# An f16 remainder on GpSimd and DMA issues on SyncE in a two-layer pre-activation convolution

## What was changed

The remainder of the 28 chunks moves from VectorE to GpSimd. The spills (`save`), the loads of filtered rows (`load_d`) and the restores move from ScalarE's program to SyncE's; ScalarE keeps its half of the loads of x. A restore still waits for the mix of its own chunk, but stands in SyncE's program in front of the store of two chunks earlier. Spills go out two chunks at a time. Results use four buffers in every phase, two in `gt` and two in `work`, which also holds `dt_`.

```diff
+        work = sb("work", [P, 4, 2, W])      # dt_ = work[0:HH]
+        def result(j):
+            if j % 4 < 2:
+                return gt[:, j % 2]
+            return work[:, 2 * (j % 2):2 * (j % 2) + 2].rearrange("p a b w -> p (a b) w")
...
 # SyncE
             def phase(n, mix, conv, stats):
...
+                if mix:
+                    for j in range(2):
+                        restore(n, j)
                 for j in range(CH):
+                    if mix and j + 2 < CH:
+                        restore(n, j + 2)
                     if mix:
                         store(n, j)
+                        if j % DG == 0 and j // DG + 2 < CH // DG:
+                            load_d(j // DG + 2)
...
                     if stats and j + ahead + 1 < CH:
                         load_stats(sp, m + 1, j + ahead + 1, both)
+                    if conv and j == CH - 1:
+                        save(m, j - 1, 1)
+                        save(m, j, 1)
+                    elif conv and j and j % 2 == 0:
+                        save(m, j - 2, 2)
...
+                for u in range(4):
+                    sp.wait_ge(d_out[u], 1 + (n + 1) * 16 * QS)
+                for q in range(2):
+                    load_d(q)
...
 # GpSimd
+            def rest(m, c):
+                big = m * CH + c
+                pool.wait_ge(conv_top, big + 1)
+                pool.wait_ge(zh_done, big + 1)
+                pool.wait_ge(z32_done, big + 1)
+                nc.gpsimd.tensor_tensor(zl[:, ring(c), 1:W + 1], z32[:, c % 2], zh[:, ring(c), 1:W + 1],
+                                        ALU.subtract).then_inc(zl_done, 1)
...
+                for j in range(CH):
+                    if conv and j + 3 < CH:
+                        rest(m, j + 3)
...
 # ScalarE
                 def gelu(j):
-                    restore(n, j)
+                    act.wait_ge(mix_done, n * CH + j + 1)
...
-                    if last(n) and j >= 2:
-                        act.wait_ge(o_out[j % 4], 1 + 32 * (OU * n + j // 4))
-                    else:
-                        act.wait_ge(o_out[(j + 2) % 4], 1 + 32 * (OU * n + (j - 2) // 4 + 1))
+                    act.wait_ge(o_out[j % 4], 1 + 32 * (OU * n + j // 4))
...
-                    if conv and j:
-                        save(m, j - 1)
...
-                        if j % DG == 0 and j // DG + 2 < CH // DG:
-                            load_d(j // DG + 2)
...
 # VectorE
-                        if j + 3 < CH:
-                            rest(m, j + 3)
```

More of the change, by code:

```diff
@@ L73, in conv_preact_kernel @@
         pa = sb("pa", [HH, 4, 2, W])
-        dt_ = sb("dwt", [HH, 4, 2, W])
+        work = sb("work", [P, 4, 2, W])
         wt = sb("wt", [P, 2, 9, C], F16)
@@ L100, in conv_preact_kernel @@
         GATE, GATE2 = 30, 31
+        dt_ = work[0:HH]
         def flat(ap):
@@ L113, in vsum @@
         def vsum(c):
-            home = (gt[:], dt_[:])[c // (SPLIT // 2)]
+            home = (gt[:], work[:])[c // (SPLIT // 2)]
             return home.rearrange("p a b w -> p (a b) w")[:, c % (SPLIT // 2), :]
@@ L225, in store, with save, load_d, restore @@
                     r = HH * h + BL * j
-                    sp.dma_start(out[n][:, r:r + BL, :], result(n, j)[half]).then_inc(o_out[j % 4], 16)
+                    sp.dma_start(out[n][:, r:r + BL, :], result(j)[half]).then_inc(o_out[j % 4], 16)
+            def save(m, c, k):
+                sp.wait_ge(evac_done, m * CH + c + k + EV0)
+                for h in range(2):
+                    r = HH * h + BL * c
+                    sp.dma_start(s_dram[:, r:r + BL * k, :], x1[C * h:C * h + SPLIT, BL * c:BL * (c + k), :]
+                                 ).then_inc(saved, 16)
+            def load_d(q):
+                k = DG * BL
+                for h in range(2):
+                    r = HH * h + k * q
+                    sp.dma_start(x1[C * h:C * h + SPLIT, k * q:k * q + k, :], d_dram[:, r:r + k, :]
+                                 ).then_inc(d_in[q], 16)
+            def restore(n, j):
+                sp.wait_ge(mix_done, n * CH + j + 1)
+                if j >= 4:
+                    sp.wait_ge(sum_done, n * CH + j - 2)
+                for h in range(2):
+                    r = HH * h + BL * j
+                    sp.dma_start(x1[C * h:C * h + SPLIT, BL * j:BL * j + BL, :], s_dram[:, r:r + BL, :]
+                                 ).then_inc(r_in[j % 4], 16)
             def load_edge(m, h):
@@ L309, in between @@
                         load_stats(sp, n + 2, k, both)
-                    for u in (2, 3):
+                    for u in (0, 1):
                         sp.wait_ge(o_out[u], 1 + 32 * OU * n)
@@ L313, in between @@
                         load_stats(sp, n + 2, k, both)
-                sp.wait_ge(saved, (n + 1) * 32 * CH)
+                sp.wait_ge(saved, (n + 1) * 16 * (CH + 2))
                 def load_plane(c):
@@ L336, in power @@
                 nc.gpsimd.tensor_tensor(col(r0), col(ve), col(PW), ALU.pow).then_inc(done, 1)
+            def rest(m, c):
[5 more added lines that the diff above has]
+                                        ALU.subtract).then_inc(zl_done, 1)
             power(g1_step, 5, VE, R0, g1_pow)
+            rest(0, 0)
+            rest(0, 1)
+            rest(0, 2)
             def phase(n, mix, conv, stats):
-                if stats:
-                    power(g1_step, G1_STEPS * (n + 2) + 5, VE, R0, g1_pow)
+                m = n + 1
+                for j in range(CH):
+                    if conv and j + 3 < CH:
+                        rest(m, j + 3)
+                    if stats and j == CH - 4:
+                        power(g1_step, G1_STEPS * (n + 2) + 5, VE, R0, g1_pow)
+                    if stats and j + 3 >= CH:
+                        rest(m + 1, j + 3 - CH)
             def between(n, conv, stats):
@@ L377, in _ @@
             norm(0, 2)
[L379 to L400, removed]
             def phase(n, mix, conv, stats):
@@ L405, in gelu @@
                 def gelu(j):
-                    restore(n, j)
+                    act.wait_ge(mix_done, n * CH + j + 1)
                     if stats and j < 2:
                         act.wait_ge(stat_used, (m + 1) * CH + SB + 3)
-                    if last(n) and j >= 2:
-                        act.wait_ge(o_out[j % 4], 1 + 32 * (OU * n + j // 4))
-                    else:
-                        act.wait_ge(o_out[(j + 2) % 4], 1 + 32 * (OU * n + (j - 2) // 4 + 1))
-                    g, b = result(n, j), mix_bank(n, j)
+                    act.wait_ge(o_out[j % 4], 1 + 32 * (OU * n + j // 4))
+                    g, b = result(j), mix_bank(n, j)
                     nc.scalar.activation(flat(g[:, 0:2]), ps[:, b, 0:N], ACT.Gelu, bias=col(BU), scale=1.0)
@@ L438, in phase @@
                     if mix:
-                        if j % DG == 0 and j // DG + 2 < CH // DG:
-                            load_d(j // DG + 2)
                         if j + 1 < CH:
                             gelu(j + 1)
-                if conv:
-                    save(m, CH - 1)
             def between(n, conv, stats):
@@ L473, in between @@
                     store_plane(c)
[L474 to L477, removed]
             images(act, phase, between)
@@ L774, in gn1 @@
                     assert done[0] == G1_STEPS
[L776 to L782, removed]
             def rest_edge(m, h):
@@ L792, in _ @@
                 gn1(0, stage)
-            rest(0, 0)
             rest_edge(0, 1)
-            rest(0, 1)
-            rest(0, 2)
             for k in range(SA0):
@@ L806, in add @@
                     dve.wait_ge(r_in[j % 4], 32 * (OU * n + j // 4 + 1))
-                    dve_.scalar_tensor_tensor(result(n, j), result(n, j), col(B0), x1[:, BL * j:BL * j + BL, :],
+                    dve_.scalar_tensor_tensor(result(j), result(j), col(B0), x1[:, BL * j:BL * j + BL, :],
                                               ALU.add, ALU.add).then_inc(sum_done, 1)
@@ L835, in phase @@
                         x1_stats(j)
-                        if j + 3 < CH:
-                            rest(m, j + 3)
[L838 to L841, removed]
+                        if stats and j + 3 == CH:
+                            rest_edge(m + 1, 1)
                         if j == 4:
@@ L906, in between @@
                         chunk_stats(n + 2, k)
+                for u in (2, 3):
+                    dve.wait_ge(o_out[u], 1 + 32 * OU * n)
                 for c in range(SPLIT):
```

## The computation

```python
# layer 0: 3x3 convolution, 64 -> 64 channels
x = x + conv3x3(_gn(x), weight * masks, bias * mask)
# layer 1
z = _gn(x)
x1, x2 = z[:, :16], z[:, 16:]
x1 = dwconv(x1, w_1xk, b_1xk)          # depthwise, 1 x 31
x1 = dwconv(x1, w_kx1, b_kx1)          # depthwise, 31 x 1
y = einsum('bchw,oc->bohw', concat(x1, x2), w1) + b1
x = x + gelu(y)
```

## Baseline

| What | us |
|---|---|
| median of 3 runs | 4190.51 (4181.2 to 4199.32) |
| the profiled execution's own time | 4200.12 |
| its span | 4197.9 |
| TensorE (PE) busy | 3417.4 (81%) |
| VectorE (DVE) busy | 3131.0 (75%) |
| ScalarE (ACT) busy | 2186.4 (52%) |
| GpSimd (POOL) busy | 17.8 (0%) |
| DMA queue q1, share of 16 engines' span | 51.5% |
| DMA queue q10, share of 16 engines' span | 30.4% |
| `xs<-in_x` on SPq, issue to landing, median | 5.0 |
| `x<-s_dw_out` on ACTq, issue to landing, median | 6.0 |

### Its profile

One profiled execution on the slowest core, in us unless ns is written; L12 is line 12 of the kernel. 1 busy time (PEld: TensorE's weight loads), 2 busy tenths in 40 slices (PEclk: granted clock), 3 DMA queues, 4 the chain that ended last, 5 costly groups with the idle time before them and its releaser, 6 DMA issues.

```text
span 4197.9 us, 150687 instructions
## 1 busy us (share of the span) xinstructions
PE 3417.4 (81%) x60162; PEld 2528.2 (60%) x60162; DVE 3131.0 (75%) x4937; ACT 2186.4 (52%) x2845; POOL 17.8 (0%) x36
## 2 busy tenths in 40 slices
PE   1897969879797887969879698787978879699885
PEld 1665656656566565656656566565656656567572
DVE  6777959778595876959779596786959769587773
ACT  1335636455463655646456464555636556465555
POOL 0000000000000000000000000000000000000000
PEclk9999989999898999989989899998989989899996
DMA  8859889797897979879788897978879798796767
GB/s 211 214 133 231 216 201 244 206 226 211 209 237 192 246 188 232 227 195 248 199 226 215 201 244 202 230 205 217 234 185 252 187 228 226 194 249 175 187 167 213
DMA packets 414663, 892.52 MB, mean 213 GB/s; under 512 B 85317, under 2 KB 209349, under 8 KB 410309
## 3 DMA queue, kind: packets, MB, share of 16 engines
q1 hardware_dynamic: 252580, 574.98, 51.5%
q10 hardware_dynamic: 161312, 307.08, 30.4%
HBM read 569.77 MB, written 311.95 MB: 210 GB/s over the span
## 4 chain that ended last, share of the span: by engine, by line
issue 90%; DMA 3%; PE 2%; DVE 1%; ACTq 1%; ACT 1%; SPq 1%; POOL 0%; POOLq 0%; DVEq 0%
DMA x<-s_x_split 1%; PE ps L549 1%; DMA gt<-in_x 1%; ACTq L399 1%; PE ps L641 1%; PE ps L643 0%; PE ps L571 0%; ACT gt L416 0%; SPq L238 0%; DMA out_y<-xs 0%; DVE st L678 0%; DMA s_dw_out<-dwt 0%; DMA x<-s_dw_out 0%; DVE x L818 0%; POOL v L336 0%
## 5 line engine op out<-in xcount | busy, mean ns | idle before, releaser
L549 PE MATMUL ps<-zh,wt 64*64 64x448 f16 (+1 forms) x34560 | 1861.9, 342 | 128.0 <-DVE x L818 71.1
L549 PEld LDWEIGHTS ps<-zh,wt 64*64 64x64 f16 x34560 | 1241.7, 108 | 649.5 <-issue 356.2
L549 PE MATMUL ps<-zl,wt 64*64 64x448 f16 (+1 forms) x17280 | 1088.7, 340 | 3.7 <-issue 3.7
L807 DVE SCALAR_TENSOR_TENSOR gt<-gt,v,x 128x896 f32<-128x896 f32 x434 | 498.1, 1148 | 436.0 <-ACT gt L416 235.0
L571 PE MATMUL ps<-x,w1n 64*64 64x448 f32 x3584 | 489.8, 610 | 379.7 <-ACT gt L416 220.7
L549 PEld LDWEIGHTS ps<-zl,wt 64*64 64x64 f16 x17280 | 655.3, 108 | 170.8 <-issue 10.6
L414 ACT ACTIVATE gt<-ps,v 128x448 f32<-128x448 f32 x434 | 275.4, 635 | 872.2 <-issue 408.7
L818 DVE SCALAR_TENSOR_TENSOR x<-ps,v,xt 64x448 f32<-64x448 f32 x896 | 612.2, 683 | 13.3
L357 ACT ACTIVATE zh<-xt,v 128x896 f16<-128x896 f32 x448 | 509.3, 1137 | 214.2 <-PE ps L549 128.9
L416 ACT ACTIVATE gt<-ps,v 64x448 f32<-64x448 f32 x868 | 546.3, 629 | 11.1
L826 DVE BATCH_NORM_STATS2 st<-x 128x6 f32<-128x448 f32 x896 | 516.5, 618 | 15.5
(11 more groups left out here) (95 smaller groups left out, 1397.9 us busy)
## 6 DMA issues: line engine op xcount, KB each, us to landing
out_y<-gt SPq DMA_DIRECT2D x868, 224.0 KB, 3.4
xs<-in_x SPq DMA_DIRECT2D x692, 224.0 KB, 5.0
xt<-in_x SPq DMA_DIRECT2D x454, 224.0 KB, 4.0
xt<-in_x ACTq DMA_DIRECT2D x442, 224.0 KB, 5.0
s_x_split<-x ACTq DMA_DIRECT2D x896, 56.0 KB, 3.7
zt<-s_x_split SPq DMA_DIRECT2D x256, 196.0 KB, 6.0
s_dw_out<-dwt ACTq DMA_DIRECT2D x256, 196.0 KB, 2.8
x<-s_dw_out ACTq DMA_DIRECT2D x224, 224.0 KB, 6.0
```

The costliest lines, as they stand in the source:

```text
L549: ins = nc.tensor.matmul(ps[tile_of(h, g), conv_bank(c) + g, e * W:(e + nr) * W], wt[halves[h], hl, 3 * ky + kx, :], zz[halves[h], row:row ...
L807: dve_.scalar_tensor_tensor(result(n, j), result(n, j), col(B0), x1[:, BL * j:BL * j + BL, :], ALU.add, ALU.add).then_inc(sum_done, 1)
```

## Expected

It took VectorE, TensorE and DMA engines as nearly full in the phase's first half, TensorE in the second. Gains of 3.9 us a phase, 62 us over 16, less some 20, left about 40: 4150 us, range 4070 to 4255.

## Measured

Slower: a run takes 3.0% more time than it did.

| | us |
|---|---|
| before, median (4 runs beside the kernel after) | 4194.91 (4181.2 to 4208.68) |
| after, median (4 runs) | 4319.31 (4311.87 to 4327.56) |
| ratio, 95% interval | 1.0297 (1.0257 to 1.0337) |

The account below looks back on a forecast made before the run.

Parts of the forecast that it names:

- SyncE's in-order queue: SyncE issuing transfers in program order: some 20 us of the 62 us gain counted as lost to it.
- the way to the other side: Loads issued a chunk later, VectorE waiting half a microsecond a chunk: about 4260 us; slower by over 0.5% had chance 0.27.
- The gain at the start of a phase: Before the second and third mix, ScalarE's restore issues of 0.95 us each go: 1.9 us a phase.
- The wait for filtered rows: In the phase's start, a 9.37 us wait, said to stay because store, wait and load are only issued elsewhere.
- VectorE's relief of 1.08 us a chunk: Subtraction taken off VectorE, said to open room in the phase's first half alone; 2 us a phase counted as gained.
- the 5 us counted: TensorE's own loss in the phase's first half, 0.97 us in 20, about 5 us over some 100 us.
- GpSimd's subtraction: Said to take twice VectorE's 1.08 us or a little more, off the path within a chunk's some 6 us.
- forecast gains of 62 us: The sum of 3.9 us a phase over 16 phases, before the loss to SyncE's queue.
- the first half: The phase's half where statistics are loaded as well; VectorE, TensorE and DMA engines were said to be nearly full.
- would take back the room: In the phase's first half, DMA engines with unchanged bytes, at 0.99, take back most of the room from VectorE's relief.

## Afterwards

### Why the prediction was wrong

The main cause of the 3.0%: SyncE's program is followed in order, and the change put the restore of chunk j+2, which waits for the mix of that chunk, in front of the store and the loads of step j. The loads of statistics and of x were therefore issued about a chunk later. Moving the restore behind the loads, with nothing else changed, brought 4319.31 us down to 4208.62 (ratio to before 1.0013); and adding the wait alone, without the restores, to a kernel that took 4172.26 us brought that one up to 4302.82 (ratios to before 0.9903 and 1.0247).

- The step that failed is the size given to "SyncE's in-order queue" in the sum: 20 us. The runs showed 111 us (the restore moved behind the loads) to 131 us (the wait alone added). The prediction saw the late issue and named it as the way to the other side, at half a microsecond of VectorE's waiting in each of some 15 chunks of 15 phases, 112 us, but counted only 20 us of it in its sum. The trace of before would have told that the wait must come: a load of statistics was issued 9.7 us ahead of its use and took 5.0 us to land, so there were under 5 us to spare, while a chunk takes about 6. Put back by about a chunk, the load had 0.9 us, in a chunk looked at closely, before VectorE was ready for its rows. TensorE's wait for VectorE to empty a bank followed, from 71.1 to 241.3 us.
- That the 112 us came near the loss is luck. VectorE's wait for statistics rose from 75.8 to 517.3 us, about 2.1 us in each of 15 chunks of the 14 phases that mix and take statistics at once, four times the half microsecond; and only about a quarter of it became time. VectorE had 381 us less to do and had room to wait: with the subtraction back on VectorE the wait was 338.1 us, and the time the same.
- The gain at the start of a phase was forecast at 1.9 us, from ScalarE no longer issuing a restore before a GELU. It was right: in the mean the second and third mix waited 4.31 and 2.97 us before and 3.50 and 2.08 after, 1.7 us together, and with the restores back on ScalarE 4.34 and 2.99 again. The forecast took 0.95 us for each issue, from a restore later in the phase; the ones before these two mixes took 0.78 us each in the trace of before. The wait for filtered rows, forecast to stay, stayed: 9.09 us against 9.37 in one phase.
- The gain from VectorE's relief of 1.08 us a chunk, 2 us a phase in the sum, was not found, though the room was larger than the 5 us counted: TensorE stood idle for 7.8 of the 100 us from 1130 to 1230 us. With the remainder on GpSimd alone the kernel took 4227.98 us against 4198.86 (ratio 1.005, 1.0025 to 1.0076); with the remainder put back on VectorE in the changed kernel it took 4329.27, the same as with it on GpSimd. With the remainder on GpSimd alone, the time taken off VectorE was spent in longer sums (1482 ns against 1148 in the mean) and in waits for restores (415.6 us against 200.9). Of GpSimd's subtraction the prediction had the time about right, 1.88 us against VectorE's 1.08, and missed what it does to VectorE beside it.
- So the forecast gains of 62 us in all were too large as well: the change with only its restores left on ScalarE took 4172.26 us against 4198.86, 27 us less, and with the restores on SyncE behind the loads 4208.62, no less than before.
- That the DMA engines, at a share of 0.99 in the first half, would take back the room was half right. Over the first 140 us of the phase their share was 0.91 before, 0.83 with the late loads, and 0.93 with the restores back on ScalarE and the loads early. A high share that falls when loads come late does not bound what late loads cost.
- A part of the loss is TensorE's own time: busy time grew by 37.1 us for the same 60162 matmuls. It goes with the late loads: with the restores back on ScalarE it was 3419.7 us, with the wait alone added to that 3458.4. Over the 140 us the granted clock was 0.89 in the mean against 0.93 before. Before, it was 1.00 from 1128 to 1238 us; after, it was 0.81 from 1151 to 1161 us and 0.75 from 1241 to 1251, so a part of each was spent at the lower of its two levels, and in each of these stretches TensorE stood idle for some 5 of the 10 us.

### What to carry to other kernels

An engine that issues DMAs in program order turns every wait in its program into a wait of all transfers behind it. Before moving a transfer with a late release in front of others, take from the trace the lead of each of those, from its issue to its first use, less the time that it takes to land; if the new wait eats more than that, the reader stalls, however free the engines are. How much of the stall becomes time depends on what else the reader has to do: here it was about a quarter. Put transfers that are released late behind those that can go early.

### What the runs showed of the hardware

VectorE's sum of two 128x896 f32 operands in SBUF took 1.15 us alone and 2.28 us in one chunk beside GpSimd's subtraction of the same size. The two took turns. With the remainder on GpSimd alone, 159 of the 448 sums began more than 0.2 us before the end of a subtraction under way; each of them ended 0.94 to 0.95 us after that subtraction, and the longest took 2.76 us. All 67 subtractions that took over 2.0 us, against a median of 1.83, began inside such a sum. VectorE's bank-emptying sums, with one operand in PSUM, kept their 683 ns, and its statistics, with one input, their 618 ns. The Trainium skill, GPSIMD Engine Reference, section Specifications, says that GpSimd shares its SBUF interfaces with VectorE and contends with instructions of two SBUF inputs; the trace agrees. The Trainium skill, GPSIMD Engine Reference, section 3.1, has GpSimd 1.96 times slower than VectorE in an f32 addition of 2048 elements; here, with one f16 input and an f16 output, it was 1884 ns against 1077, 1.75 times.

A transfer of 4 bytes took SyncE 0.24 us to issue, the two of a store 1.22 us.
